# Semaphore resets spread through a sequence's steady iteration, and two down products placed later on TensorE

### What is the reference?

```python
def _L0_attn_ref(x, ...):                       # parts p and a
    q = apply_rope((x @ W_in.T)[q part]); residual = q
    zxbcdt = rmsnorm(q, norm_pre_w) @ W_zxbcdt.T       # z, xBC, dt
    dt  = softplus(zxbcdt[..., -H_SSM:] + dt_bias)
    xBC = silu(causal_conv4(xBC) + conv_b)             # x, B, C
    y = ssd(x_ssm, dt, -exp(A_log), B, C) + D_param * x_ssm
    return rmsnorm(y * silu(z), norm_gated_w) @ W_out.T + residual

def _L0_ffn_ref(x, ...):                        # part f
    shared = silu(x @ shared_gate_w.T) * (x @ shared_up_w.T) @ shared_down_w.T
    combine = top4_of_16_in_2_of_4_groups(sigmoid(x @ router_w.T) + correction_bias)
    hw = silu(einsum('sc,ech->esh', x, gate_w)) * einsum('sc,ech->esh', x, up_w) * combine
    return shared + einsum('esh,ehc->sc', hw, down_w)

x = x + layernorm(_L0_attn_ref(layernorm(x), ...))
x = x + layernorm(_L0_ffn_ref(layernorm(x), ...))
```

### What does the change do?

The resets of semaphores that stood in one block at the end of an iteration are handed out over the iteration on GpSimd, ScalarE and VectorE: `settled(names)` lowers those named, each behind its last wait, and the block at the end passes over them. Their number is the same. On TensorE `down(10)` moves behind `project_z(2, 0)` and `project_x(5)`, and `down(11)` behind the router's `logits`; `final_moments` on VectorE moves behind `dt_finish` and `conv(0)`. All this is in the steady iteration; `tail`, `drain` and the rest stay.

```diff
-        def settle(eng, who, part):
+        def settle(eng, who, part, closed=()):
             for n, (waiter, p_, k, _) in SEM.items():
-                if waiter == who and p_ == part and k:
+                if waiter == who and p_ == part and k and n not in closed:
                     eng.sem_inc(sem[n], -k)
...
# on GpSimd, ScalarE and VectorE alike (pool, act, dve)
+            def settled(*names):
+                for n in names:
+                    assert SEM[n][0] == "ACT" and n not in closed
+                    act.sem_inc(sem[n], -SEM[n][2])
+                    closed.add(n)
...
# GpSimd, end of the iteration
-                root_y(1); rope_sum(1); rest(9); root_q(1); norm_mixed(1); norm_x1(0); combine(10); norm_x1(1)
-                combine(11); rest(10); rest(11)
+                settled("y_ready"); root_q(0); combine(9); root_y(1); settled("ssy_ready"); rope_sum(1); rest(9)
+                settled("rope_ready"); root_q(1); norm_mixed(1); norm_x1(0); combine(10)
+                settled("ssq_ready", "mixed_moments", "cb_loaded0"); norm_x1(1); settled("x1_moments"); combine(11)
+                rest(10); settled("product_ready"); rest(11)
                 settle_p(); settle_a(); settle_f()
...
# ScalarE: 13 of its resets go into the iteration, as
-                gate(0); conv_first(1); conv_silu(0); score_tanh(); conv_first(2); round_hidden(0)
+                gate(0); settled("na_ready"); conv_first(1); settled("dt_read", "tmp_free"); conv_silu(0)
...
+                settled("a_for_ACT"); round_hidden(9); square_q(1); settled("qrot_ready"); gate(10); h_high(0)
+                h_high(1); gate(11); settled("p_for_ACT"); norm_x1(0); round_hidden(10); norm_x1(1); round_hidden(11)
                 settle_p(); settle_a(); settle_f()
...
# VectorE, start and end of the iteration
-                dt_bias_add(0); dt_bias_add(1); conv(4); f_low(0); dt_bias_add(2); f_low(1); conv(5)
-                route_logits(); dt_bias_add(3)
+                dt_bias_add(0); dt_bias_add(1); conv(4); f_low(0); dt_bias_add(2); f_low(1); settled("fh_ready")
+                conv(5); route_logits(); dt_bias_add(3); dt_finish(); conv(0)
                 if g: final_moments()
-                dt_finish(); conv(0); up(0); conv(1); ...
+                up(0); conv(1); ...
...
-                mixed_out(1); up(10); norm_q(1); h_low(0); add_x(1); h_low(1); up(11)
+                settled("p_for_DVE"); mixed_out(1); settled("out_ready", "ry_ready"); up(10); norm_q(1); h_low(0)
+                add_x(1); settled("rq_ready", "mixed_stats"); h_low(1); settled("hh_ready"); up(11)
...
# TensorE
                 project_z(0, 0); project_z(1, 0); ffn_by_channel(0); project_x(4); ffn_by_channel(1)
+                settled("ffn_in_ready"); project_z(2, 0); project_x(5)
                 if g: down(10)
-                settled("ffn_in_ready"); project_z(2, 0); project_x(5)
+                logits(0); logits(1)
                 if g: down(11); settled("last_split")
-                logits(0); logits(1); project_z(3, 0); project_x(0); gate(0); project_x(1); up(0); project_x(2)
+                project_z(3, 0); project_x(0); gate(0); project_x(1); up(0); project_x(2); gate(1); up(1)
```

More of the change, by code:

```diff
@@ L217, in build @@
                     ("U2", "DVE", "DVE"), ("G3", "ACT", "ACT"), ("G4", "ACT", "ACT"), ("U3", "DVE", "DVE"),
[L218 to L221, removed]
+                    ("U4", "DVE", "DVE"), ("G5", "ACT", "ACT"), ("U5", "DVE", "DVE"), ("G6", "ACT", "ACT"),
+                    ("U6", "DVE", "DVE"), ("G7", "ACT", "ACT"), ("U7", "DVE", "DVE"), ("G8", "ACT", "ACT"),
+                    ("U8", "DVE", "DVE"), ("G9", "ACT", "ACT"), ("U9", "DVE", "DVE"), ("G10", "ACT", "ACT"),
+                    ("U10", "DVE", "DVE"), ("G11", "ACT", "ACT"), ("U11", "DVE", "DVE"))}, {
                 ("a", "ACT"): (
@@ L687, in result_stored @@
                 pool.sem_inc(sem["xn_free"], 1)
+            closed = set()
+            def settled(*names):
+                for n in names:
+                    assert SEM[n][0] == "POOL" and n not in closed
+                    pool.sem_inc(sem[n], -SEM[n][2])
+                    closed.add(n)
             def settle_p():
-                settle(pool, "POOL", "p")
+                settle(pool, "POOL", "p", closed)
             def settle_a():
-                settle(pool, "POOL", "a")
+                settle(pool, "POOL", "a", closed)
             def settle_f():
-                settle(pool, "POOL", "f")
+                settle(pool, "POOL", "f", closed)
             def settle_g():
-                settle(pool, "POOL", "g")
+                settle(pool, "POOL", "g", closed)
             def lead():
@@ L718, in iteration @@
                 if g: result_stored()
-                decayed(0); decayed(1); rest(3); combine(4); gated(0); combine(5); rest(4); mask(2); decayed(2)
-                rest(5); norm_px(); mask(3); gated(1); combine(6); gated(2); rest(6); root_y(0); combine(7)
-                rope_sum(0); rest(7); norm_mixed(0); combine(8); gated(3); rest(8); root_q(0); combine(9)
-                root_y(1); rope_sum(1); rest(9); root_q(1); norm_mixed(1); norm_x1(0); combine(10); norm_x1(1)
-                combine(11); rest(10); rest(11)
+                settled("seg_loaded0", "seg_loaded1"); decayed(0); decayed(1); rest(3); combine(4); gated(0)
+                combine(5); rest(4); mask(2); settled("seg_loaded2"); decayed(2); rest(5); settled("xdt_ready")
+                norm_px(); settled("px_moments"); mask(3); gated(1); settled("seg_loaded3"); combine(6); gated(2)
+                rest(6); root_y(0); combine(7); rope_sum(0); rest(7); norm_mixed(0); combine(8); gated(3); rest(8)
+                settled("y_ready"); root_q(0); combine(9); root_y(1); settled("ssy_ready"); rope_sum(1); rest(9)
+                settled("rope_ready"); root_q(1); norm_mixed(1); norm_x1(0); combine(10)
+                settled("ssq_ready", "mixed_moments", "cb_loaded0"); norm_x1(1); settled("x1_moments"); combine(11)
+                rest(10); settled("product_ready"); rest(11)
                 settle_p(); settle_a(); settle_f()
                 if g: settle_g()
+                closed.clear()
                 own.settle()
@@ L923, in final_norm, with settled @@
                 act.sem_inc(sem["normalised"], 1)
+            closed = set()
+            def settled(*names):
+                for n in names:
+                    assert SEM[n][0] == "ACT" and n not in closed
+                    act.sem_inc(sem[n], -SEM[n][2])
+                    closed.add(n)
             def settle_p():
-                settle(act, "ACT", "p")
+                settle(act, "ACT", "p", closed)
             def settle_a():
-                settle(act, "ACT", "a")
+                settle(act, "ACT", "a", closed)
             def settle_f():
-                settle(act, "ACT", "f")
+                settle(act, "ACT", "f", closed)
             def settle_g():
-                settle(act, "ACT", "g")
+                settle(act, "ACT", "g", closed)
             def begin(name):
@@ L968, in iteration @@
                 silu_z(2, 0); conv_silu(5); exp_table(); softplus(); conv_first(0); silu_table(); silu_z(3, 0)
-                gate(0); conv_first(1); conv_silu(0); score_tanh(); conv_first(2); round_hidden(0)
-                conv_silu(1); gate(1); silu_z(0, 1); conv_silu(2); gate(2)
+                gate(0); settled("na_ready"); conv_first(1); settled("dt_read", "tmp_free"); conv_silu(0)
+                score_tanh(); conv_first(2); round_hidden(0); settled("logits_ready"); conv_silu(1); gate(1)
@@ L971, in iteration @@
+                silu_z(0, 1); conv_silu(2); gate(2)
                 if g: final_norm()
                 conv_first(3); round_hidden(1); silu_z(1, 1); round_hidden(2); evac_B(); conv_silu(3); gate(3)
-                gate(4); evac_CB(); silu_z(2, 1); exp_table(); decays(); exp_seg(0); round_hidden(3)
-                exp_seg(1); silu_table(); gate(5); silu_z(3, 1); round_hidden(4); round_hidden(5); gate(6)
-                exp_table(); exp_seg(2); evac_y(0); norm_x(0); exp_seg(3); silu_table(); gate(7); square_y(0)
@@ L976, in iteration @@
[L976 to L979, removed]
+                settled("conv_ready"); gate(4); evac_CB(); silu_z(2, 1); exp_table(); decays(); exp_seg(0)
+                round_hidden(3); exp_seg(1); silu_table(); gate(5); settled("acs_ready", "shared_ready"); silu_z(3, 1)
@@ new lines, in iteration @@
+                round_hidden(4); round_hidden(5); gate(6); exp_table(); exp_seg(2); evac_y(0); norm_x(0); exp_seg(3)
+                silu_table(); gate(7); square_y(0); settled("xn_free", "masked"); evac_xT(0); evac_y(1)
+                round_hidden(6); square_y(1); round_hidden(7); gate(8); norm_x(1); square_q(0); settled("px_norm")
+                evac_y(2); evac_xT(1); square_y(2); round_hidden(8); gate(9); evac_y(3); square_y(3)
```

(50 more changed lines are left out.)

### What does the profiler show before the change?

The page is one execution under the profiler, slowest core; times in us unless marked ns, Lnnn a source line. Parts: engine busy times, 40 slices in busy tenths (PEclk is TensorE's granted clock), DMA queues, the critical chain, the costliest instruction groups (busy, mean ns, idle before and its releaser), DMA issues. The chain is left out here.

```text
span 3095.5 us, 65583 instructions
## 1 busy us (share of the span) xinstructions
PE 3013.1 (97%) x21248; PEld 2563.6 (83%) x21248; DVE 2401.3 (78%) x5232; ACT 1911.0 (62%) x4117; POOL 2052.0 (66%) x2311
## 2 busy tenths in 40 slices
PE   5799999999999999999999999999999999999997
PEld 4688888888888888888888888888888888888876
DVE  5877887778887778887778887778787778877763
ACT  5566665666666566666556666566666666666562
POOL 2477666677666677666677666776666776666774
PEclk8999999999999999999999999999999999999998
DMA  3122222222222222222222222222222232222222
GB/s 127 42 70 90 75 79 64 68 68 89 75 67 69 71 74 82 79 68 62 65 88 79 79 69 61 68 89 78 80 62 68 68 89 75 77 67 68 68 77 48
DMA packets 153546, 227.35 MB, mean 73 GB/s; under 512 B 30624, under 2 KB 98976, under 8 KB 153504
## 3 DMA queue, kind: packets, MB, share of 16 engines
q1 hardware_dynamic: 136608, 210.05, 21.2%
q0 software_dynamic: 16896, 16.78, 3.5%
HBM read 174.87 MB, written 35.13 MB: 68 GB/s over the span
## 5 line engine op out<-in xcount | busy, mean ns | idle before, releaser
L659 POOL TENSOR_TENSOR hidL<-hid,hidH 128x512 fp32r<-128x512 f32 x384 | 559.5, 1457 | 166.8 <-ACT hidH L914 159.0
L914 ACT CAST hidH<-hid 128x512 fp32r<-128x512 f32 x384 | 236.9, 617 | 430.4 <-POOL hid L654 366.5
L1130 DVE SCALAR_TENSOR_TENSOR xc<-apb,cw,xc 128x511 f32<-128x511 f32 (+2 forms) x576 | 428.1, 748 | 77.3 <-ACT xc L834 49.2
L1626 PE MATMUL acc<-WDH,hidH 128*128 128x256 f32 x1536 | 456.3, 297 | 7.4 <-POOLq L661 4.4
L1626 PE MATMUL acc<-WDH,hidL 128*128 128x256 f32 x1536 | 429.5, 280 | 0.0
L1626 PE MATMUL acc<-WDL,hidH 128*128 128x256 f32 x1536 | 429.3, 279 | 0.0
L654 POOL TENSOR_TENSOR hid<-hid,cb 128x512 f32<-128x512 f32 x256 | 346.9, 1355 | 40.1 <-POOL zs L630 13.1
L1253 DVE TENSOR_TENSOR hid<-hid,fpb 128x512 f32<-128x512 f32 x384 | 259.9, 677 | 98.8 <-PE fpb L1448 87.7
L1448 PE MATMUL fpb<-fTh,UH 128*128 128x512 f32 x768 | 336.5, 438 | 0.0
L1448 PE MATMUL fpb<-fTh,GH 128*128 128x512 f32 x768 | 317.3, 413 | 0.4 <-DVEq L1041 0.4
L852 ACT ACTIVATE seg<-seg,acs 128x128 f32<-128x128 f32 x1024 | 313.4, 389 | 3.8 <-POOL seg L614 3.3
(11 more groups left out here) (191 smaller groups left out, 8624.0 us busy)
## 6 DMA issues: line engine op xcount, KB each, us to landing
seg<-acs_row SPq DMA_DIRECT2D x128, 512.0 KB, 4.4
cb<-c_row SPq DMA_DIRECT2D x512, 128.0 KB, 2.9
xsP<-in_x SPq DMA_DIRECT2D x32, 512.0 KB, 3.6
xc<-qrot SPq DMA_DIRECT2D x32, 512.0 KB, 3.3
xc<-in_x SPq DMA_DIRECT2D x32, 512.0 KB, 4.3
out<-xc SPq DMA_DIRECT2D x32, 512.0 KB, 2.9
out<-xn POOLq DMA_DIRECT2D x32, 512.0 KB, 6.3
ZL_loaded<-in_wzx_t SPq DMA_DIRECT2D x2, 512.0 KB, 4.6
```

The source lines that it names most:

```text
L659: own.do(G.tensor_tensor(hidL[:, j % 2, :], hid[:, j % 2, :], hidH[:, j % 2, :].bitcast(fp32), ALU.subtract))
L914: A.copy(hidH[:, j % 2, :], hid[:, j % 2, :]).then_inc(sem["hidden_high"], 1)
L1130: ins = V.scalar_tensor_tensor(xc[:, b, s:], src[:, 0:T - s], cw[:, b, TAPS - 1 - s:TAPS - s], xc[:, b, s:], ALU.mult, ALU.add)
L1626: ins = nc.tensor.matmul(dst, l[:, w, tk], r[:, j, :], start=j == 0 and t % 2 == 0 and n == 0, stop=j == HB - 1 and n == 2, skip_group_che ...
```

### How long did it take before?

| what | value |
|---|---|
| time, median of three runs | 3087.72 us (3087.05 to 3088.45) |
| the profiled execution, its time and its span | 3097.12 us, 3095.5 us |
| busy over the span: PE, DVE, ACT, POOL | 97%, 78%, 62%, 66% |
| PE busy in the 960 us from 600 to 1560 | 958.53 us |
| granted TensorE clock from 200 to 2900 us | 1.00 |

### Faster or slower?

Slower: a run takes 0.52% more time than it did.

| kernel | median | range | beside it, the kernel before |
|---|---|---|---|
| changed, with the prediction | 3103.69 us | 3101.48 to 3104.15 (5 runs) | 3087.77 us (3087.05 to 3088.45); ratio 1.0052, 95% interval 1.004 to 1.0063 |
| changed, on another occasion | 3105.65 us | 3100.32 to 3107.18 (9 runs) | 3096.37 us (3087.51 to 3099.37); ratio 1.0027, interval 1.0016 to 1.0037 |

The change makes the kernel slower, by 0.3 to 0.5%. The kernel before varies by about as much as the difference: it has times from 3087 to 3099 us.

The account below looks back on a forecast made before the run. The prediction took TensorE to bound the steady loop (busy 958.53 of 960 us); a loss of 0.75 us an iteration, likeliest about 22 us over 29 iterations, gave 3109 us, with a range of 3093 to 3126 us.

Parts of the forecast that it names:

- VectorE's time is not on TensorE's path: At the turn of the iteration: resets cost VectorE much of 2.96 us, which was held not to delay TensorE.
- only what TensorE waits for at the start of an iteration counts: Steady loop: TensorE busy 958.53 of 960 us, so only its wait at the iteration's start, 0.31 us for GpSimd, matters.
- the put-off `down(10)` uncovers the wait for ScalarE: Iteration start: `project_z(2, 0)` must wait for the bank of `za0`, freed by ScalarE; TensorE 0.75 us later.
- The forecast's way to the other side: ScalarE's last cast 0.6 us earlier, leaving a 0.31 us gain, 9 us over the loop, 3079 us; faster by over 0.2%: 0.10.
- nothing behind gives it back: Rest of the iteration: TensorE has no other idle time, so the 0.75 us lost at the start stays lost.
- a shorter gap on ScalarE: Ahead of `conv_first(4)`: handing out 13 resets shortens ScalarE's gap from 1.08 to about 0.4 us.
- 22 us: Likeliest loss over 29 iterations from TensorE's wait at the iteration's start, within 15 to 41 us.

### Why the forecast came true in size, and where its reason failed

- The main cause of the loss is a part of the change that the forecast did not price at all; it held that "VectorE's time is not on TensorE's path". The part is the moments of the output norm (`final_moments`), moved on VectorE from ahead of `dt_finish` to behind `conv(0)`. With the moments alone put back, the changed kernel took 3095.64 us, the same as the kernel before beside it (3096.11 us; ratio 0.9996, 0.9986 to 1.0005), while the changed kernel itself took 3105.65 us against 3096.37 us. With the moments alone moved, the kernel before took 3127.16 us.
- How it costs time: the moments had filled VectorE's wait for ScalarE's softplus. Moved away, they leave VectorE idle for 0.65 and 0.27 us, and then stand, 1.8 us long, ahead of `conv(1)`. With the moments put back VectorE waits 0.44 us for TensorE in another place, so `conv(1)` is 0.48 us later with them moved, and not 0.92 us. The banks that TensorE wants next come free behind `conv` and ScalarE's `conv_silu`, so it gets to `project_z(1, 1)` 0.32 us later in each of 29 iterations (22.75 us after the first transposes with the moments moved, 22.43 us with them put back).
- Step "only what TensorE waits for at the start of an iteration counts": wrong, and the step that failed. TensorE also waited 20 to 23 us into the iteration, for banks that VectorE's and ScalarE's steps free, and a delay of it by up to some 0.70 us costs nothing there. The busy time of 958.53 in 960 us hid it, as a matmul that waits is shown as a longer or a later overlapping one: `cumulate()` started 0.28 us behind the matmul ahead of it, where the pace is 0.12 us, and was not marked as idle.
- Step "the put-off `down(10)` uncovers the wait for ScalarE": the mechanism was right and well sized. Forecast were a wait until 1.2 us past the transposes and 0.75 us lost behind it; measured were 1.08 us, and 0.62 us lost at `project_z(3, 0)`. ScalarE's gap, forecast at 0.4 us, measured 0.20 us. With TensorE's order alone changed, and so with ScalarE's resets still in the gap, the wait was 1.48 us and the kernel took 3112.62 us against 3096.11 us. The forecast's way to the other side, ScalarE's last cast 0.6 us earlier, did not come: the cast starts 1.36 us after the first transposes in the changed kernel and 1.26 us in the kernel before.
- Step "nothing behind gives it back": wrong. The slack of 0.70 us in the middle of the iteration takes it up whole: with resets and order together TensorE is 0.6 us later at `project_z(3, 0)` and 0.08 us earlier at `project_z(1, 1)`, and an iteration takes 93.44 us against 93.50 us. More than that, with the moments moved the put-off products are a gain: putting them back in the changed kernel gave 3125.5 us and 94.48 us an iteration against 93.77 us, since `project_x(5)` comes earlier for them and VectorE's `conv(5)` starts 6.53 instead of 7.26 us after the first transposes, with the rest of its chain behind it.
- The resets: taken as a shorter gap on ScalarE, rightly. With TensorE's order changed, 93.87 us an iteration fall to 93.44 with them, 0.43 us, and it may be more: 93.87 us goes with the short form of a small instruction of GpSimd (the last section has it), and the one iteration with the long form took 94.23 us. With TensorE's order of before the resets gave 0.06 us (94.54 to 94.48, moments moved in both). The resets alone were not run.
- The time of 3109 us, forecast against 3103.69 measured, was therefore near by luck: 22 us came from a wait that in truth costs nothing net beside the resets, where the loss comes from a chain of VectorE that was not looked at. By iterations the loss is 29 times 0.27 us (93.77 less 93.50), 8 us, and that is what the comparison with the kernel before at 3096.37 us shows. The 16 us beside the kernel before at 3087.77 us has 8 us more, which the changed kernel's own iterations do not hold; that part stays open, and the section at the end has a possible reason.

The Trainium skill, in "Perfetto Trace Analysis", section "Optimization Strategy", has the reader look for the gaps between slices on the engine that sets the time and for the semaphore that ends them, and says that the same bubble repeating can mean too few buffers for the next tile. This case agrees, with the gaps read from starts: the repeated bubble at `cumulate()` (0.28 us between starts where the pace is 0.12) and at `project_z(1, 1)` is TensorE waiting for one of three banks. Whether a fourth bank would end it was not run.

### What carries over to other kernels?

When an engine is busy for 99.8% of a stretch, compare the starts of its matmuls with their usual pace before calling it gapless: here some 0.70 us of slack in each iteration showed in starts alone, and it decided what a delay elsewhere costs. Work on a second engine that has been put into one of its waits is free there; moved away, it costs what no other wait of that engine takes up (here 0.48 of 0.92 us in the changed kernel, and all of it with the moments alone moved). So price every moved step of a diff, the small one on the engine with 78% busy time too. And of a change with several parts, run the parts: here one gains with the other (the resets with the new order, 0.43 us at least) and next to nothing without it (0.06 us), and one turns from a loss into a gain (the order, +0.37 us alone as measured and about +0.75 us like with like, -0.71 us beside the moved moments). Where a kernel has two lengths of iteration, compare iterations of the same kind.

### What did the runs show of the hardware?

The kernel before has two lengths of iteration, 93.5 and 93.1 us, in one and the same execution, and what differs at their outset is one small instruction of GpSimd. The timelines of the second profile of the kernel before, first ahead of a short iteration and then ahead of a long one:

```profile
581.99 0.87 DVE L1219 SCALAR_TENSOR_TENSOR xc<-xc,rstd 128x256 f32<-128x256 f32 x2
582.00 0.19 POOL L589 TENSOR_SCALAR ve<-mv 128x2 f32<-128x2 f32 x1
...
675.10 0.87 DVE L1219 SCALAR_TENSOR_TENSOR xc<-xc,rstd 128x256 f32<-128x256 f32 x2
675.11 0.52 POOL L589 TENSOR_SCALAR ve<-mv 128x2 f32<-128x2 f32 x1
```

GpSimd's instruction on 2 elements a partition starts 0.01 us behind VectorE's in both, and takes 0.19 us once and 0.52 us the other time. GpSimd's next steps, up to the rounded hidden block that `down(10)` waits for, are later by 0.3 to 0.4 us, and TensorE starts `down(10)` at 2.50 instead of 2.20 us after the first transposes. VectorE's instruction there reads two operands from SBUF. The Trainium skill, in "SBUF — State Buffer", section "Who interferes with whom", says that such an instruction contends with a GpSimd instruction that reads SBUF, and that the one issued later blocks. The long form agrees with it: in every run it ends 0.05 us after the first of VectorE's two instructions (0.48 us each) has ended, so that it takes 0.52 us when it starts 0.01 us behind, 0.49 us at 0.04 us behind, and 0.35 us at 0.18 us behind, as in most iterations of the changed kernel. That in the 0.19 us GpSimd got in first is an inference: VectorE's instruction is shown as starting first there too.

The traces tie the short form to the short iteration. The second profile of the kernel before has it ahead of three iterations in the middle of the loop, and these three take 93.1 us. With TensorE's order alone changed, 28 of 29 iterations have it and take 93.87 us but for the loop's ends, and the one without it takes 94.23 us.

A difference of some 0.4 us in an iteration, times 29, is 12 us, as much as the kernel before varies between its runs (3087.05 to 3099.37 us). The long profile of 3097.12 us had no short iteration in the middle of the loop, the one of 3093.29 us had three. But of the 3.8 us between these two executions the loop holds only 1.6, and the other 2.3 lie ahead of the loop and behind it. An execution of 3087 us was not profiled, so that it is made of short iterations is possible and not shown. In the changed kernel `down(10)` comes 3.7 us after the transposes ahead of it and no longer waits for this chain, and the second half of its loop shows one length.
